# Standardising the final sums on ScalarE, and joining the last four tiles from PSUM in two pairs

## What was changed

ScalarE now standardises the first seven halves, as x * rstd + shift, in the same steps in which VectorE did. GpSimd forms shift = -mean * rstd with two small products behind its power. The weighing of the last half moves ahead of the join of the last but one. TensorE sums the last two tiles into another PSUM bank and signals after each pair; VectorE joins each pair straight from PSUM, takes its statistics, standardises and adds; the last store becomes two of half the size.

```diff
@@ gpsimd
             def half_power(n):
-                power(4 * B + n, slice(n % NH * TH, (n % NH + 1) * TH))
+                tiles = slice(n % NH * TH, (n % NH + 1) * TH)
+                power(4 * B + n, tiles)
+                cc.then(pl.tensor_tensor(shift[:, tiles], mv[:, tiles, 0], rstd[:, tiles], ALU.mult))
+                pl.tensor_tensor(shift[:, tiles], shift[:, tiles], minus[:, tiles], ALU.mult).then_inc(s_shift, 1)
...
-            for n in range(NH * B - 1):
-                weigh(n + 1)
+            for n in range(final):
+                if n + 1 < final:
+                    weigh(n + 1)
                 half_power(n)
-                if n + 1 < NH * B - 1:
+                if n + 1 == final - 1:
+                    weigh(final)
+                if n + 1 < final:
                     join(n + 1)
                 add(n)
-            half_power(NH * B - 1)
+            for q in range(2):
+                power(4 * B + final + q, slice(TH + q * TH // 2, TH + (q + 1) * TH // 2))
@@ scalar
+            def sum_standardise(n):
+                b, hf = divmod(n, NH)
+                act.wait_ge(s_shift, n + 1)
+                for t in range(hf * TH, (hf + 1) * TH):
+                    last = nc.scalar.activation(fin[b][:, t, :], ye[b][0][:, t, :], ACT.Identity, bias=shift[:, t:t + 1],
+                                                scale=rstd[:, t:t + 1])
+                last.then_inc(s_std, 1)
...
+            for n, k in enumerate(STANDARDISE_AT):
+                late_hooks[k // (2 * CS)].setdefault(k % (2 * CS), []).append(lambda n=n: sum_standardise(n))
...
             store_sums(3, 0)
-            store_sums(3, 1)
+            for n in range(len(STANDARDISE_AT), NH * B - 1):
+                sum_standardise(n)
@@ tensor
+                    if (b, hf) == (B - 1, NH - 1) and t >= TH // 2:
+                        o = psM[:, (t - TH // 2) * P:(t - TH // 2 + 1) * P]
...
-            down(3, 1)
+            down(3, 1, 0, TH * CS // 2).then_inc(s_dn, 1)
+            down(3, 1, TH * CS // 2)
@@ vector (its sum_standardise and the hooks for it are gone)
+            def final_sums(q):
+                rows, src = ye[B - 1][0], (psO[:, HALF:HALF + TH * P // 2], psM[:, 0:TH * P // 2])[q]
+                if q == 0:
+                    dve.wait_ge(s_pc, FINAL_PC)
+                dve.wait_ge(s_dn, final + q + 1)
+                cf.then(v.scalar_tensor_tensor(rows[:, pair(q), :], src.rearrange("p (t d) -> p t d", t=TH // 2),
+                                               1.0 / (WSCALE * HSCALE), rows[:, pair(q), :], ALU.mult, ALU.add))
+                for t in range(pair(q).start, pair(q).stop):
+                    cf.mark(v.bn_stats(bst[:, t, :], rows[:, t, :]))
...
+                v.tensor_scalar(vare[:, pair(q)], mv[:, pair(q), 1], LN_EPS, None, ALU.add).then_inc(s_var, 1)
...
+            final_sums(0)
+            final_standardise(0)
+            final_sums(1)
+            dve.wait_ge(s_fin, final)
+            final_add(0)
+            final_standardise(1)
+            final_add(1)
```

More of the change, by code:

```diff
@@ L407, in sandwich_kernel @@
         rstd = sb("rstd", [P, T])
+        minus = sb("minus", [P, T])
+        shift = sb("shift", [P, T])
         lg = sb("lg", [P, T, E])
@@ L536, in sandwich_kernel @@
         s_tok = sem("vector_token_chain")
+        s_shift = sem("sum_shift_ready")
         s_sig = sem("softmax_ready")
@@ L738, in _ @@
                     sp.dma_start(ye[b][k][:, tiles, :], y_t[k, b][:, tiles, :]).then_inc(s_y[n], 16)
-            for n in range(NH * B):
-                b, hf = divmod(n, NH)
+            final = NH * B - 1
+            for n in range(final + 2):
+                b, hf = divmod(min(n, final), NH)
                 tiles = slice(hf * TH, (hf + 1) * TH)
+                if n >= final:
+                    tiles = slice(TH + (n - final) * TH // 2, TH + (n - final + 1) * TH // 2)
                 sp.wait_ge(s_fin, n + 1)
                 sp.dma_start(out_t[b][:, tiles, :], fin[b][:, tiles, :]).then_inc(s_out, 16)
-            sp.wait_ge(s_out, 16 * NH * B)
+            sp.wait_ge(s_out, 16 * (final + 2))
         @block.gpsimd
@@ L952, in half_power @@
             def half_power(n):
-                power(4 * B + n, slice(n % NH * TH, (n % NH + 1) * TH))
+                tiles = slice(n % NH * TH, (n % NH + 1) * TH)
+                power(4 * B + n, tiles)
+                cc.then(pl.tensor_tensor(shift[:, tiles], mv[:, tiles, 0], rstd[:, tiles], ALU.mult))
+                pl.tensor_tensor(shift[:, tiles], shift[:, tiles], minus[:, tiles], ALU.mult).then_inc(s_shift, 1)
+            cc.then(pl.memset(minus[:], -1.0))
+            final = NH * B - 1
             weigh(0)
             join(0)
-            for n in range(NH * B - 1):
-                weigh(n + 1)
+            for n in range(final):
+                if n + 1 < final:
+                    weigh(n + 1)
                 half_power(n)
-                if n + 1 < NH * B - 1:
+                if n + 1 == final - 1:
+                    weigh(final)
+                if n + 1 < final:
                     join(n + 1)
                 add(n)
-            half_power(NH * B - 1)
+            for q in range(2):
+                power(4 * B + final + q, slice(TH + q * TH // 2, TH + (q + 1) * TH // 2))
         @block.scalar
@@ L1421, in down @@
                     last.then_inc(s_dn, 1)
+                return last
             def shared(b, hooks, late=None):
@@ L1924, in sum_statistics @@
                 v.tensor_scalar(vare[:, t], mv[:, t, 1], LN_EPS, None, ALU.add).then_inc(s_var, 1)
[L1926 to L1936, removed]
             def choice():
@@ L1943, in _ @@
             combine = {CHOICE_AT: [choice]}
-            for n, k in enumerate(STANDARDISE_AT):
-                combine.setdefault(k, []).append(lambda n=n: sum_standardise(n))
             for n, k in enumerate(STATISTICS_AT):
@@ L1951, in _, with pair @@
             final = NH * B - 1
-            sum_standardise(final - 2)
             sum_statistics(final - 1)
[L1954 to L1963, removed]
+            def pair(q):
+                return slice(TH + q * TH // 2, TH + (q + 1) * TH // 2)
@@ new lines, in final_sums @@
+            def final_sums(q):
[7 more added lines that the diff above has]
+                    cf.mark(v.bn_stats(bst[:, t, :], rows[:, t, :]))
+                cf.wait()
+                for t in range(pair(q).start, pair(q).stop):
+                    cf.mark(v.bn_aggr(mv[:, t, :], bst[:, t, :]))
+                cf.wait()
+                v.tensor_scalar(vare[:, pair(q)], mv[:, pair(q), 1], LN_EPS, None, ALU.add).then_inc(s_var, 1)
@@ new lines, in final_standardise, with final_add @@
+            def final_standardise(q):
+                dve.wait_ge(s_rstd, 4 * B + final + q + 1)
+                for t in range(pair(q).start, pair(q).stop):
+                    cf.mark(v.tensor_scalar(fin[B - 1][:, t, :], ye[B - 1][0][:, t, :], mv[:, t, 0:1], rstd[:, t:t + 1],
+                                            ALU.subtract, ALU.mult))
+                cf.wait()
+            def final_add(q):
+                rows = slice((B - 1) * T + pair(q).start, (B - 1) * T + pair(q).stop)
+                v.tensor_tensor(fin[B - 1][:, pair(q), :], fin[B - 1][:, pair(q), :], x1[:, rows, :], ALU.add).then_inc(s_fin, 1)
@@ L1966 @@
+            final_sums(0)
[5 more added lines that the diff above has]
+            final_add(1)
+FINAL_PC = 1 + 2 * NH * B + NH * B - 2
 N_CST_IND = 6 + 2 + 4
```

## The computation

```python
def _layernorm(x, axis=-1, eps=1e-05):
    m = jnp.mean(x, axis=axis, keepdims=True)
    v = jnp.var(x, axis=axis, keepdims=True)
    return (x - m) / jnp.sqrt(v + eps)
...
shared = jax.nn.silu(x @ sg) * (x @ su) @ sd          # hidden width 1024
return shared + SCALE * routed.reshape(b, s, h)       # routed: top 2 of 8 experts
...
x = x + _layernorm(_L0_attn_ref(_layernorm(x, axis=-1), ...), axis=-1)
x = x + _layernorm(_L0_ffn_ref(_layernorm(x, axis=-1), ...), axis=-1)
```

## The kernel as it stood

| what | before |
|---|---|
| time, median of 3 (lowest to highest) | 948.85 us (946.66 to 951.41) |
| profiled execution: time, span | 949.62 us, 947.9 us |
| busy: TensorE, VectorE, ScalarE, GpSimd | 848.3, 718.9, 550.1, 270.4 us |
| shares of the chain that ended last: PE, DVE | 59%, 23% |

### Its profile

The page is one execution under the profiler, slowest core; times in us unless marked ns, Lnnn a source line. Parts: engine busy times, 40 slices in busy tenths (PEclk is TensorE's granted clock), DMA queues, the critical chain, the costliest instruction groups (busy, mean ns, idle before and its releaser), DMA issues.

```text
span 947.9 us, 17586 instructions
## 1 busy us (share of the span) xinstructions
PE 848.3 (89%) x6273; PEld 418.2 (44%) x6273; DVE 718.9 (76%) x1666; ACT 550.1 (58%) x802; POOL 270.4 (29%) x271
## 2 busy tenths in 40 slices
PE   3679899999999999998999999999979699998773
PEld 1133344345334434533434443443555477774433
DVE  7987787785897787688588769850688468875994
ACT  6945446645646555563565556556646367867651
POOL 7310421001402061230214132015013314443773
PEclk9989999999999999999899999999989799999997
DMA  6500640110030040021003003000200223303311
GB/s 181 164 18 2 182 133 1 41 28 1 1 90 1 2 113 1 1 57 36 2 9 91 1 2 90 1 4 13 67 1 6 83 68 123 107 29 113 102 35 34
DMA packets 52746, 48.18 MB, mean 51 GB/s; under 512 B 5577, under 2 KB 41296, under 8 KB 52666
## 3 DMA queue, kind: packets, MB, share of 16 engines
q1 hardware_dynamic: 49338, 42.39, 16.5%
q0 software_dynamic: 3328, 4.73, 1.5%
HBM read 20.72 MB, written 16.02 MB: 39 GB/s over the span
## 4 chain that ended last, share of the span: by engine, by line
PE 59%; DVE 23%; issue 8%; POOL 3%; DMA 3%; ACT 2%; SPq 1%; DVEq 0%; ACTq 0%; POOLq 0%
PE psX L1322 11%; PE psX L1274 10%; PE psS L1348 9%; PE psS L1349 8%; DVE mxh L1664 5%; DVE KL L1655 3%; DVE probs L1813 2%; DVE bst L1533 2%; PE psS L1399 2%; PE psS L1400 2%; PE psS L1401 2%; DVE Q L1655 2%; PE psS L1351 2%; DVE V L1822 2%; PE psX L1399 1%
## 5 line engine op out<-in xcount | busy, mean ns | idle before, releaser
L1664 DVE TENSOR_REDUCE mxh<-psX 128x1 f32<-128x512 f32 x496 | 321.5, 686 | 92.7 <-PE psX L1277 59.5
L1017 ACT ACTIVATE probs<-psS 128x1024 f32<-128x1024 f32 x256 | 259.9, 1024 | 204.5 <-PE psS L1351 155.1
L1348 PE MATMUL psS<-Q,K 128*128 128x512 f16 x512 | 194.9, 381 | 4.2 <-issue 3.4
L1349 PE MATMUL psS<-Q,K 128*128 128x512 f16 x512 | 194.6, 380 | 0.0
L1274 PE MATMUL psX<-K,Q 128*128 128x512 f16 x496 | 180.4, 385 | 15.4 <-DVE mxh L1664 8.0
L1322 PE MATMUL psX<-probs,V 128*32 128x512 f32 x1024 | 136.4, 605 | 0.1
L1274 PEld LDWEIGHTS psX<-K,Q 128*128 128x128 f16 x496 | 46.2, 98 | 115.9 <-issue 46.6
L763 POOL TENSOR_TENSOR rstd<-vare,mhalf 128x8 f32<-128x8 f32 (+1 forms) x24 | 34.8, 1451 | 201.9 <-DVE vare L1545 186.1
L1351 PEld LDWEIGHTS psS<-devS,both_of 128*128 128x128 f16 x576 | 56.3, 98 | 69.2 <-issue 1.6
L1822 DVE SCALAR_TENSOR_TENSOR V<-V,psS 128x512 f32<-128x512 f32 x64 | 43.5, 684 | 53.7 <-ACT V L1099 41.1
L1348 PEld LDWEIGHTS psS<-Q,K 128*128 128x128 f16 x512 | 50.3, 98 | 71.7 <-issue 18.2
(11 more groups left out here) (235 smaller groups left out, 1595.6 us busy)
## 6 DMA issues: line engine op xcount, KB each, us to landing
xs<-in_L_attn_x_dram SPq DMA_DIRECT2D x8, 512.0 KB, 4.3
Q<-Q SPq DMA_DIRECT2D x16, 256.0 KB
K<-K SPq DMA_DIRECT2D x16, 256.0 KB
K<-KL SPq DMA_DIRECT2D x16, 256.0 KB
y_dram<-xfw SPq DMA_DIRECT2D x8, 512.0 KB, 5.6
xg_dram<-xfw SPq DMA_DIRECT2D x5, 528.0 KB, 5.8
K<-xg_dram SPq DMA_DIRECT2D x8, 330.0 KB, 3.1
Q<-in_L_ffn_rg_dram SPq DMA_DIRECT2D x8, 256.0 KB, 2.8
```

What stands on the lines that cost most here:

```text
L1017: nc.scalar.activation(probs[:, u % 8, :], psS[u % 2][:], ACT.Exp, scale=SCALE).then_inc(s_exp, 1)
L1348: mm(o, K1[:, hd, kt], Q1[:, hd, cols], start=True, stop=False)
L1349: last = mm(o, K2[:, hd, kt], Q2[:, hd, cols], start=False, stop=not pieces)
L1664: v.tensor_reduce(mxh[:, a, g * TH + qt % TH, h:h + 1], src, AX_X, ALU.max).then_inc(free, 1)
```

## A guess before measuring

The prediction took VectorE to bound the last shared batches, with TensorE's 6.3 us per period the next floor. It summed 4 + 1 + 0.5 = 5.5 us saved, giving 943.4 us, range 940.0 to 947.0.

## Measured

The kernel needs nearly the same time, 0.2% less.

The changed kernel takes 947.68 us (median of 20 runs, 946.29 to 951.94); the kernel before, run beside it, takes 949.85 us (20 runs, 946.66 to 953.68). The ratio is 0.998, 95% interval 0.997 to 0.9989: about 2 us faster, where 5.5 were forecast.

A forecast was written before the change was run, and what follows sets the result against it.

The forecast's parts named there:

- The sign: Whole kernel: faster by over 0.5% at chance 0.60, within 0.5% at 0.36, slower at 0.04.
- 4 us inside the shared steps: Last shared batches: up to 5 x 1.1 = 5.5 us off VectorE's path, counted as 4 because VectorE sometimes waits for ScalarE.
- the 1.5 us at the end: Tail: 1 us from the rearranged last half, plus 0.5 us from a last addition and store half as large.
- VectorE bounds the stage, so the 1.1 us per half that it is spared come off: Last shared batches: VectorE busy 24.39 of 25 us; 1.10 us per half leaves its path, five halves, up to 5.5 us.
- ScalarE's and GpSimd's loads fit into the new period: Shared stage: ScalarE's load per period rises from about 4.7 to 6.0 us, which fits in 7.3; GpSimd had 17.97 of 25.
- the wait for the bias: Shared stage: ScalarE waits for GpSimd's power (1.03 us) and two small products before the next gate; 4 us counted, not 5.5.
- ScalarE pays 1.26 us, as for its weighing: Shared stage: four standardising activations per half cost ScalarE 1.26 us, taken from its weighing of the same shape.
- the last weighing moves into GpSimd's idle time: Tail: weighing the last half (1.04 + 1.27 us) moves ahead to where GpSimd is idle.
- the tail is 1 us shorter, and the smaller last addition and store give 0.5 us: Tail: 1 us net of the power's later place; 0.5 us as the last addition (0.69 us) and last store are half as large.
- The two powers in series: Tail: two of GpSimd's powers remain one after the other, each on half the columns; allowed for in the 1 us gain.
- The rival in the prediction: ScalarE's 1.26 us, bias wait and GpSimd's products cost more than VectorE saves: about 951 us; slower overall had chance 0.04.

The follow-up runs named there:

- the end part made alone: On the changed kernel, the five standardisings in the shared steps go back to VectorE; earlier weighing, ScalarE for halves 5 and 6 and the pairs stay; 950.38 us against 949.2.

## Afterwards

### Why the prediction was wrong

The prediction said 943.4 us, 5.5 us faster than before; the kernel became about 2 us faster (947.68 us against 949.85). The sign was right. Of the terms, 4 us inside the shared steps were too many (2.5 us came), and the 1.5 us at the end were not there at all: the end part made alone saved nothing, and in its trace it costs 0.9 us.

**The main cause.** In the steady half batches, the third to the fifth, the bound moved from VectorE to a ring through GpSimd and ScalarE, and the period per half fell by 0.68 us (8.41 to 7.73) although 1.10 us of work left VectorE. GpSimd's addition of a half waits for ScalarE's standardising, which waits for the bias, which waits for the power; and the power stands in GpSimd's order behind the weighing of the next half, and that behind the addition of the half before. Each of these steps begins within 0.2 us of the end of the one before, so one turn takes the whole 7.73 us. Two cuts inside the ring show it. With the addition at a quarter of its size the period was 7.17 us and the kernel took 944.84 us; without the two products that form the bias it was 7.12 us and 945.5 us. ScalarE's own time was not the bound by itself: with its standardising at a quarter, 0.49 us instead of 1.65, the period fell to 7.54 us only (946.51 us). There GpSimd and VectorE ran almost without a gap and stretched each other's operations.

**The step: VectorE bounds the stage, so the 1.1 us per half that it is spared come off.** This is the step that failed first. VectorE was the busiest engine before the change (24.39 of 25 us), but about 2.2 us of each period of 8.41 were not work: the low halves took 1.44 and 1.23 us instead of 0.68, and adding a constant to four columns 1.03 instead of 0.17, while GpSimd was in an operation of its own. The prediction then checked that ScalarE's and GpSimd's loads fit into the new period, and a load that fits says nothing of a cycle of waits. It named the wait for the bias, and took 1.5 us off for it over five halves. With the move inside the shared steps made alone, the stretch from the first weighing to the last low half fell by 2.47 us (55.85 to 53.38) and the kernel took 947.22 us against 949.2: 2.5 us instead of 4. The first two halves gained nothing: ScalarE had a weighing in the same step as the first standardising, and a copy from PSUM and a wait for the bias ahead of the second, and VectorE waited 0.86 and 2.25 us for ScalarE's SiLU; after them the changed kernel was still 0.17 us behind. Three steady periods then gave 3 x 0.68 us, and the low half behind the fifth standardising took 0.85 us instead of 1.45.

**The step: ScalarE pays 1.26 us, as for its weighing.** It pays 1.65 us. A weighing activation takes 389 ns and a standardising one 482 ns, on tiles of the same shape. The second takes its bias as well as its scale from a column per partition. The Trainium skill's page "ScalarE: Activation LUTs", section "What ACT_TABLE_LOAD costs", gives about 93 ns for each such operand; 482 - 389 = 93 ns agrees. The two also differ in their function, copy against identity, which no run separates. The 0.39 us per half stand in the ring, but what they cost the period by themselves no run shows: 1.16 us less on ScalarE gave back 0.19 us.

**The step: the last weighing moves into GpSimd's idle time.** GpSimd was idle there, but VectorE was not. GpSimd's two operations met two of the last low halves on VectorE, which took 1.43 and 0.94 us instead of 0.68 and 0.69, on the path. With the end part made alone the stretch to the last low half grew by 1.00 us (55.85 to 56.85) and the kernel took 950.38 us against 949.2; the ratio's interval, 0.9997 to 1.0022, includes no change, so the loss rests on the trace. The Trainium skill's page "SBUF — State Buffer", section "SBUF: two separate sides", calls the port pair that VectorE and GpSimd share "an exclusive lock", taken also by a VectorE operation with two inputs in SBUF. The traces agree: the low half, with both inputs in SBUF, is stretched, up to 1.69 us, while VectorE's product, which reads one input from PSUM, stays at 0.67 to 0.69 us in the same stretch.

**The step: the tail is 1 us shorter, and the smaller last addition and store give 0.5 us.** VectorE's last addition did come 0.8 us sooner after the last low half (12.44 us instead of 13.26). But the chain that the prediction read stops at that addition, some 7 us before the span's end. By the traces the span ends when GpSimd has drained (the instruction DRAIN at the program's end): 8.57 us in all eight traces (before, after, six variants), with GpSimd's last instruction 8.86 to 8.95 us before the span's end. VectorE's last addition and the store, which follow GpSimd's last power, are hidden behind that. From the last low half to GpSimd's last end it is 11.39 us before and 11.34 after. The two powers in series that the prediction saw are why: the first pair's power waits for GpSimd's last-but-one addition, and VectorE takes the second pair only after standardising the first, with TensorE done at 932.7 and VectorE idle until 935.5. That GpSimd's end sets the span's end was not tested by shortening GpSimd's last work alone. It rests on the eight traces, in which the drain took the same 8,567 ns whether the last store had landed 2.8 or 4.1 us after its start, and on the last half stored once instead of in two parts, which landed 0.4 us later behind the last addition and left the time as it was within the noise (947.92 us against 947.68).

**The rival in the prediction**, a wait for the bias and GpSimd's products that cost more than VectorE saves, named two steps of the ring and had the wrong size: leaving out the two products took 0.61 us off a half, and with them the gain survived. That GpSimd's addition closes the ring it did not say.

### What to carry to other kernels

When work leaves the busiest engine for two others that serve each other, don't compare loads: write down the cycle of waits, start to start, around one period, with the order in which each engine takes its instructions; its sum is a floor for the new period. A busy share also counts the time in which another engine stretches an operation; compare the same operation where that engine is idle. An idle stretch of an engine is free only if what it would run there doesn't hold up the engine that bounds. Before shortening a tail, find which engine's last instruction the end of the program hangs on.

### What the runs showed of the hardware

- GpSimd's drain at the end of the program takes 8,567 ns in all eight traces, against 464 to 732 ns for VectorE's in the kernels before and after. A last store that had landed 4.3 us after GpSimd's last instruction (943.2 - 938.95, before) was still 4.5 us ahead of the drain's end (947.7).
- A VectorE operation of 4 columns (the variance plus a constant) takes 0.17 us by itself and 1.04 us when GpSimd is in the middle of adding two rows of 512 columns; it ends with GpSimd's operation. The stretching goes both ways: GpSimd's addition of 512 columns took 1.60 us instead of 1.27 when VectorE's low half came first.
- GpSimd's power costs 1.02 us on 4 columns and 0.71 to 0.80 us on 2, and a plain product on 4 columns 0.20 us: split in two, in series, the power of the last half cost 0.71 + 0.80 us instead of 1.02.
